# Preparing an LSTM-like recurrence's weights: which engine centres, scales and splits them

**Trace summary.** How to read it: one execution, slowest core, us unless ns; L and a number is a source line. 1 busy time by engine, 2 the same in 40 slices (tenths; PEclk the granted TensorE clock), 3 DMA queues, 4 the chain that set the end, 5 groups by cost and what they waited for, 6 DMA issues and landing times.

```text
span 578.3 us, 26616 instructions; the slowest of 8 cores (572.8 to 578.3 us)
## 1 busy us (share of the span) xinstructions
PE 513.2 (89%) x11041; PEld 438.1 (76%) x11041; DVE 465.3 (80%) x1694; ACT 351.3 (61%) x908; POOL 339.0 (59%) x401
## 2 busy tenths in 40 slices
PE   0498756899999999999999999999998899999993
PEld 0265434678888888888888888888888899999993
DVE  1888589888888888888888888888976688778775
ACT  0589545566766666676666667666675455554552
POOL 6156446987888888788878888887884100000000
PEclk9999977999999999999999999999999999999997
DMA  5930000000000000000000000000000121111111
GB/s 100 229 112 2 2 0 1 2 3 3 4 3 2 3 5 4 2 4 3 3 3 4 3 2 5 4 3 3 3 4 3 30 58 40 31 31 38 33 31 31
DMA packets 13005, 12.28 MB, mean 21 GB/s; under 512 B 2705, under 2 KB 12882, under 8 KB 12882
## 3 DMA queue, kind: packets, MB, share of 16 engines
q1 hardware_dynamic: 12450, 10.53, 8.2%
q10 hardware_dynamic: 432, 0.02, 0.0%
HBM read 6.34 MB, written 4.19 MB: 18 GB/s over the span
## 4 chain that ended last, share of the span: by engine, by line
PE 71%; DVE 10%; ACT 7%; issue 5%; POOL 4%; DMA 2%; ACTq 1%; DVEq 0%; POOLq 0%
PE bank L1203 11%; PE bank L1217 10%; PE bank L1196 9%; PE bank L1131 8%; PE bank L1118 8%; PE bank L1271 6%; PE bank L1142 5%; PE bank L1150 3%; PE bank L1299 3%; POOL probs_lo L379 2%; DVE chunk_max L545 2%; PE bank L1061 2%; PE bank L1165 2%; DMA bqk_raw<-in_L_conv_bk_dram 2%; ACT g_n L904 2%
## 5 line engine op out<-in xcount | busy, mean ns | idle before, releaser
L379 POOL TENSOR_TENSOR probs_lo<-probs 128x512 f16<-128x512 f32 x256 | 264.3, 1057 | 63.2 <-ACT probs L926 62.8
L545 DVE TENSOR_REDUCE chunk_max<-bank 128x1 f32<-128x512 f32 x256 | 174.9, 685 | 27.5 <-PE bank L1118 19.6
L926 ACT ACTIVATE probs<-bank 128x512 f32<-128x512 f32 x256 | 150.8, 591 | 19.1 <-PE bank L1131 18.1
L1118 PE MATMUL bank<-keys,queries 128*128 128x512 f16 x256 | 99.7, 390 | 4.4 <-DVE chunk_max L545 3.3
L1131 PE MATMUL bank<-queries,keys 128*128 128x128 f16 x1024 | 100.9, 222 | 2.0 <-ACT queries L920 1.0
L1217 PE MATMUL bank<-l_hi,U_lo 128*128 128x64 f16 x696 | 79.2, 193 | 0.0
L1217 PE MATMUL bank<-l_lo,U_hi 128*128 128x64 f16 x696 | 79.2, 193 | 0.0
L1217 PE MATMUL bank<-l_hi,U_hi 128*128 128x64 f16 x696 | 79.2, 193 | 0.0
L1217 PEld LDWEIGHTS bank<-l_lo,U_hi 128*128 128x128 f16 x696 | 62.6, 98 | 19.8
L1142 PE MATMUL bank<-vals,probs 128*128 128x66 f16 x1024 | 75.1, 196 | 0.2 <-ACT mix_q L930 0.2
L1131 PEld LDWEIGHTS bank<-queries,keys 128*128 128x128 f16 x1024 | 61.1, 98 | 9.1 <-ACT probs L926 6.4
(11 more groups left out here) (211 smaller groups left out, 1426.9 us busy)
## 6 DMA issues: line engine op xcount, KB each, us to landing
x_all<-in_x_dram SPq DMA_DIRECT2D x16, 256.0 KB, 9.8
out_dram<-y_out SPq DMA_DIRECT2D x64, 64.0 KB, 2.1
V_raw<-in_L_ffn_V_i_dram SPq DMA_DIRECT2D x1, 256.0 KB, 9.3
U_raw<-in_L_ffn_U_i_dram SPq DMA_DIRECT2D x1, 256.0 KB, 9.1
V_raw<-in_L_ffn_V_c_dram SPq DMA_DIRECT2D x1, 256.0 KB, 8.3
U_raw<-in_L_ffn_U_c_dram SPq DMA_DIRECT2D x1, 256.0 KB, 8.5
V_raw<-in_L_ffn_V_o_dram SPq DMA_DIRECT2D x1, 256.0 KB, 7.7
U_raw<-in_L_ffn_U_o_dram SPq DMA_DIRECT2D x1, 256.0 KB, 7.3
```

The costliest lines, as they stand in the source:

```text
L379: pool.tensor_tensor(probs_lo[:, k % PARTS, :], probs[:, k % FULL, :], probs_top[:, k % FULL, :], ALU.subtract).then_inc(low_done, 1)
L545: V.tensor_reduce(chunk_max[:, c:c + 1], peak_bank(u, c)[:, :], AX.X, ALU.max).then_inc(peak_read, 1)
L926: A.activation(probs[:, k % FULL, :], score_ps[k % 2][:, :], ACT.Exp, bias=LN_SHIFT, scale=score_scale).then_inc(exp_done, 1)
L1118: E.matmul(peak_bank(u, c)[:, :], queries[:, u * P:(u + 1) * P], keys[:, c * CH:(c + 1) * CH], start=True, stop=True).then_inc(peak_scored, 1)
```

**Starting point.**

| | before |
|---|---|
| median time of three runs | 578.93 us |
| time of the profiled execution | 580.05 us |
| span of its slowest core | 578.3 us (cores 572.8 to 578.3) |
| busy in the span: PE, DVE, ACT, POOL | 89%, 80%, 61%, 59% |
| first score of the slots (line 1131) | 75.2 us |
| granted TensorE clock, 71 to 79 us, 84 to 90 us, after 104 us | 0.60, 0.69, 1.00 |

**Computes.**

```python
def _L0_conv_ref(x, Wq, bq, Wk, bk, Wv, bv, Wo, bo):   # on the channel-normalised x
    q = relu(x @ Wq + bq); k = relu(x @ Wk + bk); v = relu(x @ Wv + bv)   # (4096, 32) each
    out = softmax(q @ k.T) @ v
    return relu(out @ Wo + bo)

def _L0_ffn_ref(x, U_i, V_i, b_i, U_f, V_f, b_f, U_c, V_c, b_c, U_o, V_o, b_o):
    # along the 4096 tokens; xi, xg, xo = x @ U + b
    def step(carry, xs):
        h, c = carry
        i_t = sigmoid(xi_t + h @ V_i)
        g_t = tanh(xg_t + h @ V_c)
        o_t = sigmoid(xo_t + h @ V_o)
        c_new = h * c + i_t * g_t
        h_new = o_t * tanh(c_new)
        return ((h_new, c_new), h_new)

x = x + _L0_conv_ref(_ln_c(x), ...)
t = _to_tokens(x)
t = t + _L0_ffn_ref(_ln_t(t), ...)      # _ln_t normalises each token over its 256 channels
```

**Change tried.** PE adds b/256 to the negated column means of U by one more product (a row of 1/256 against the bias row). ACT copies the result from PSUM to SBUF. GpSimd, not DVE, adds it to U, in three gates; the bias is now loaded as one row and no longer scaled or broadcast by DMA. ACT scales U itself, once into the fp16 high part and once into PSUM, where DVE scaled it with the bias. GpSimd, not DVE, forms V's low parts, from a scaled copy that ACT now writes to an SBUF tile free by then. The shift of the tokens, 1 before, becomes 2 over the power of two in the scale of U, held per partition. DVE keeps the peaks of U (now behind GpSimd's centring), the factors and U's low parts.

```diff
--- before.py
+++ after.py
@@ -55,8 +55,8 @@
     HIGH_LAG, MIX_LAG = 2, 2
     FULL, PARTS = 5, 5
 
-    HIGH_V_AT, HIGH_U_AT = ((0, 1), (0, 4), (0, 6)), ((1, 1), (1, 2), (1, 3))
-    TOKEN_SHIFT = 1.0
+    HIGH_V_AT, HIGH_U_AT = ((0, 1), (0, 4), (0, 6)), ((1, 1), (1, 2), (1, 4))
+    LOW_V_AT, LOW_U_AT = ((0, 2), (0, 5), (0, 7)), ((1, 2), (1, 4), (1, 6))
     LEAD = 4
     WHEN = {'copy_mix': 2, 'turn_mix': 3, 'copy_turned': 4, 'project': 4, 'row_sums': 4, 'attended': 5, 'stats': 6, 'roots': 7, 'norm': 9, 'turn_tokens': 10, 'high': 11, 'low': 10, 'turn_max': 6, 'row': 6, 'added': 5, 'root': 7, 'shifted': 7}
     STEP = {'state': 2, 'gates': 3, 'cell': 3, 'tanh': 5, 'hidden': 5, 'cell_sum': 4, 'hidden_lo': 5, 'state_lo': 2, 'state_o': 2}
@@ -88,7 +88,8 @@
         V_raw, U_raw = sb("V_raw", [P, KC, 3, C]), sb("U_raw", [P, KC, 3, C])
         V_hi, V_lo = sb("V_hi", [P, KC, 3 * C], h16), sb("V_lo", [P, KC, 3 * C], h16)
         U_hi, U_lo = sb("U_hi", [P, KC, 3 * C], h16), sb("U_lo", [P, KC, 3 * C], h16)
-        bias_raw = sb("bias_raw", [P, 3, C])
+        bias_row, bias_share, U_shift = sb("bias_row", [1, 3, C]), sb("bias_share", [1, P]), sb("U_shift", [P, 3 * C])
+        token_shift = sb("token_shift", [P, 1])
         mean_of = sb("mean_of", [P, P])
         W_raw = sb("W_raw", [P, KC, 3, D])
         Wq_hi, Wq_lo = sb("Wq_hi", [P, KC, QK], h16), sb("Wq_lo", [P, KC, QK], h16)
@@ -154,7 +155,8 @@
         peaks_ready, tops_turned, tops_spread, tops_back, var_scaled, wo_ready, conv_ready = (
             sem("peaks_ready"), sem("tops_turned"), sem("tops_spread"), sem("tops_back"), sem("var_scaled"), sem("wo_ready"), sem("conv_ready"))
         V_high, U_high, low_parts_done, edge_rows = sem("V_high"), sem("U_high"), sem("low_parts_done"), sem("edge_rows")
-        means_ready, U_scaled = sem("means_ready"), sem("U_scaled")
+        means_ready, means_copied, U_centred, U_factors, V_low = (
+            sem("means_ready"), sem("means_copied"), sem("U_centred"), sem("U_factors"), sem("V_low"))
         x_loaded = [sem(f"x_loaded{g}") for g in range(GROUPS)]
         g_stats, g_rstd_ready, g_shifted, g_normed, g_turned, g_hi_done, g_lo_done = (
             sem("g_stats"), sem("g_rstd_ready"), sem("g_shifted"), sem("g_normed"), sem("g_turned"),
@@ -187,9 +189,13 @@
         h_done, h_turned, y_ready, y_stored = sem("h_done"), sem("h_turned"), sem("y_ready"), [sem("y_stored_even"), sem("y_stored_odd")]
         gap_ready, gap_turned, flag_ready, gap_chain = sem("gap_ready"), sem("gap_turned"), sem("flag_ready"), sem("gap_chain")
 
-        def scaled_part(k):
-
-            return z_step[k % 2][:, 0:2 * C].rearrange("p (c n) -> p c n", c=KC)
+        def scaled_U(g):
+
+            return z_step[g % 2][:, 0:2 * C].rearrange("p (c n) -> p c n", c=KC)
+
+        def scaled_V(g):
+
+            return g_n[:, :, :, :].rearrange("p a j n -> p (a j) n")[:, KC * g:KC * (g + 1), :]
 
         def wait(eng, s, value):
 
@@ -274,7 +280,7 @@
             for g, (v, u, b) in enumerate(((V_i, U_i, b_i), (V_c, U_c, b_c), (V_o, U_o, b_o))):
                 sp.dma_start(V_raw[:, :, g, :], v.rearrange("(k p) n -> p k n", p=P)).then_inc(l_loaded, 16)
                 sp.dma_start(U_raw[:, :, g, :], u.rearrange("(k p) n -> p k n", p=P)).then_inc(l_loaded, 16)
-                sp.dma_start(bias_raw[:, g, :], b.rearrange("(a n) -> a n", a=1).broadcast_to((P, C))).then_inc(l_loaded, 16)
+                sp.dma_start(bias_row[:, g, :], b.rearrange("(a n) -> a n", a=1)).then_inc(l_loaded, 16)
 
             sp.wait_ge(const_ready, 1)
             for r in range(2):
@@ -337,6 +343,7 @@
             pool.memset(vals[:, :, D:VW], 1.0)
             pool.memset(vals[:, :, VW + D:2 * VW], 0.0)
             pool.memset(max_cols[:, :], 0.0)
+            pool.memset(bias_share[:, :], 1.0 / C)
             pool.memset(mean_of[:, :], -1.0 / C).then_inc(ident_ready, 1)
             pool.wait_ge(ident_ready, 4)
             pool.memset(queries[QK:P, :], 0.0)
@@ -351,6 +358,20 @@
                     low_row(queries, g_qf, 1, g_queries, g_queries_low, t)
 
 
+            def centre_inputs():
+                pool.wait_ge(means_copied, 1)
+                pool.wait_ge(l_loaded, 16 * 9)
+                for g in range(3):
+                    shift = U_shift[:, g * C:(g + 1) * C].unsqueeze(1).broadcast_to((P, KC, C))
+                    pool.tensor_tensor(U_raw[:, :, g, :], U_raw[:, :, g, :], shift, ALU.add).then_inc(U_centred, 1)
+
+            centre_inputs()
+
+            def low_V(g):
+                pool.wait_ge(V_high, g + 1)
+                cols = slice(g * C, (g + 1) * C)
+                pool.tensor_tensor(V_lo[:, :, cols], scaled_V(g), V_hi[:, :, cols], ALU.subtract).then_inc(V_low, 1)
+
             def span_roots():
                 pool.wait_ge(span_ready, 1)
                 pool.tensor_tensor(inv_r[:, :], span[:, :], minus_half[:, 0:1], ALU.pow).then_inc(roots_ready, 1)
@@ -381,6 +402,8 @@
             def slot(u, c):
                 if u < TILES:
                     low_weights(u, c)
+                if (u, c) in LOW_V_AT:
+                    low_V(LOW_V_AT.index((u, c)))
                 for a in token_at("roots", u, c):
                     scaled_variance(a)
                 for a in token_at("root", u, c):
@@ -462,18 +485,10 @@
             halves = (0.5, 1.0, 0.5)
 
             def state_peaks(g):
+                dve.wait_ge(U_centred, g + 1)
                 last = V.tensor_reduce(l_peaks[:, g:g + 1], U_raw[:, :, g, :], AX.XY, ALU.max, apply_absolute_value=True)
                 if g == 2:
                     last.then_inc(peaks_ready, 1)
-
-            def centre_inputs():
-                dve.wait_ge(means_ready, 1)
-                first_two = U_raw[:, :, 0:2, :].rearrange("p k g n -> p k (g n)")
-                V.tensor_tensor(first_two, z_step[0][:, :].unsqueeze(1).broadcast_to((P, KC, 2 * C)), first_two, ALU.add)
-                V.tensor_tensor(U_raw[:, :, 2, :], z_step[1][:, 0:C].unsqueeze(1).broadcast_to((P, KC, C)), U_raw[:, :, 2, :], ALU.add)
-                for g, half in enumerate(halves):
-                    last = V.tensor_scalar(bias_raw[:, g, :], bias_raw[:, g, :], half * Z / C / TOKEN_SHIFT, None, ALU.mult)
-                link(last)
 
             def spans():
                 dve.wait_ge(tops_back, 2)
@@ -483,26 +498,17 @@
             def factors():
                 dve.wait_ge(roots_ready, 1)
                 link(V.tensor_scalar(inv_r[:, :].bitcast(i32), inv_r[:, :].bitcast(i32), 0x7F800000, None, ALU.bitwise_and))
-                V.tensor_scalar(var_by[:, :], inv_r[:, :], inv_r[:, :], 1.0 / 16, ALU.mult, ALU.mult).then_inc(var_scaled, 1)
+                V.tensor_scalar(var_by[:, :], inv_r[:, :], inv_r[:, :], 1.0 / 4, ALU.mult, ALU.mult).then_inc(var_scaled, 1)
                 for g, half in enumerate(halves):
-                    last = V.tensor_scalar(U_by[:, g:g + 1], inv_r[:, :], half * Z / 4, None, ALU.mult)
-                link(last)
-
-            def scaled_U(g):
-
-                dve.wait_ge(low_parts_done, g + 2)
-                bias = bias_raw[:, g, :].unsqueeze(1).broadcast_to((P, KC, C))
-                V.scalar_tensor_tensor(scaled_part(3 + g), U_raw[:, :, g, :], U_by[:, g:g + 1], bias, ALU.mult, ALU.add).then_inc(U_scaled, 1)
-
-            def low_V(g):
-                dve.wait_ge(V_high, g + 1)
-                cols = slice(g * C, (g + 1) * C)
-                V.tensor_tensor(V_lo[:, :, cols], scaled_part(g), V_hi[:, :, cols], ALU.subtract).then_inc(low_parts_done, 1)
+                    last = V.tensor_scalar(U_by[:, g:g + 1], inv_r[:, :], half * Z / 2, None, ALU.mult)
+                last.then_inc(U_factors, 1)
+                link(V.reciprocal(token_shift[:, :], inv_r[:, :]))
+                link(V.tensor_scalar(token_shift[:, :], token_shift[:, :], 2.0, None, ALU.mult))
 
             def low_U(g):
                 dve.wait_ge(U_high, g + 1)
                 cols = slice(g * C, (g + 1) * C)
-                V.tensor_tensor(U_lo[:, :, cols], scaled_part(3 + g), U_hi[:, :, cols], ALU.subtract).then_inc(low_parts_done, 1)
+                V.tensor_tensor(U_lo[:, :, cols], scaled_U(g), U_hi[:, :, cols], ALU.subtract).then_inc(low_parts_done, 1)
 
             def first_state():
                 V.memset(hc[:, :, :], 0.0).then_inc(first.hc_ready, 1)
@@ -520,22 +526,10 @@
                     spread_tops(misc, 3, 2)
                     spans()
                     scale_out_bias()
-                if (u, c) == (0, 4):
-                    low_V(0)
                 if (u, c) == (0, 6):
                     factors()
-                    low_V(1)
-                    scaled_U(0)
-                if (u, c) == (0, 7):
-                    low_V(2)
-                    scaled_U(1)
-                if (u, c) == (1, 1):
-                    low_U(0)
-                    scaled_U(2)
-                if (u, c) == (1, 4):
-                    low_U(1)
-                if (u, c) == (1, 6):
```

(36 more changed lines are left out.)

**After the run.** The edit hardly moved the run time (-0.36%).

| | before | after |
|---|---|---|
| median time | 579.58 us (22 runs) | 577.22 us (22 runs) |
| ratio, with its 95% interval | | 0.9964 (0.9952 to 0.9976) |
| spans of the cores, profiled run | 572.8 to 578.3 us | 570.6 to 575.3 us |

A forecast was written before the change was run, and what follows sets the result against it. The prediction took DVE to bound the kernel where the change acts; about 2.0 us ahead of the slots plus 3 of 5.5 us in the first 16 slots made 5 us, 578.9 - 5 = 574 us; predicted 574.2 us, 571.0 to 578.0 us.

The forecast's parts named there:

- the forecast 5 us: Whole kernel: about 2.0 us gained ahead of the slots plus 3 us counted from the first 16 slots.
- DVE as the limit of the first slots: First 16 slots: DVE bounds the kernel; its load falls by 5.5 us, of which 3 us count as gain.
- What took the rest of those 5.5 us: First 16 slots: GpSimd becomes nearly as tight as DVE, 21.3 us of some 28 us, with PE's clock at 0.78.
- PE's low clock: Slower case: GpSimd's added work makes PE idle longer at low clock, cancelling 5 us; 580.5 us, slower given 0.04.
- 2.0 us gained ahead of the slots: Ahead of the slots: 2.4 us of centring and bias scaling leave DVE, less 0.3 to 0.4 us on PE.
- The mis-sized term: PE's mean products ahead of the slots: two more add 0.7 us, 0.3 to 0.4 us reaching tile 0's maxima.
- GpSimd's centring free: Ahead of the first exponential: GpSimd's three centrings fit, as it has nothing else to do; no cost counted.
- The lead lasts to the end: Behind slot 16: order and loads are the old ones, so the 5 us lead should last to the end.

**Why the prediction was wrong.**

The main cause of the gain is the work taken from DVE inside the first two tiles of the attention: there the changed kernel gained 2.95 us in the median of the cores. The main causes why only about 2.1 of the forecast 5 us arrived are two costs ahead of the slots, which cancel the 2.0 us forecast there, and 0.9 us lost once, about 98 us into the slots.

**DVE as the limit of the first slots: right.** The prediction read DVE at 6.93 of 7.00 us there, took 5.5 us of load from it in the first 16 slots and counted 3 us of gain, since GpSimd would become nearly as tight. DVE was busy 6.84 to 6.93 of 7.00 us there in all eight cores. The max row of tile 2, ScalarE's copy of that tile's row maxima into the queries, came 25.39 us behind the first exponential before, and 22.44 us after. With V's three low parts put back on DVE, and ScalarE waiting for them as before, it came at 24.27 us, and the ratio to the kernel before rose from 0.9964 to 0.9991 (0.9981 to 1.0001). That the 3 us were hit so closely is in part luck: they were an estimate, and the cores gained 1.8 to 3.0 us.

**What took the rest of those 5.5 us: only partly right.** GpSimd is indeed busy 6.00 of 6.00 us from 84 to 90 us in seven of the eight cores, and V's low parts take 1.15 us each on it. PE's low clock the prediction named, but priced it only within its 3 us; ScalarE it did not name here. Both stand in the chain of waits of the slowest core after the change: PE at 5.89 of 6.00 us from 84 to 90 us with a granted clock of 0.66, that is largely at 1.2 GHz rather than 2.4 GHz; and ScalarE, whose two scalings of each gate's U (mean 0.72 and 0.69 us) stand between the exponentials, with 6.26 of 7.00 us busy. The cores, which run one program, show that the course of the clock counts: the five with a granted clock of 0.50 from 71 to 79 us all reached the max row of tile 2 at 22.44 us, the three with 0.57, 0.71 and 0.79 only at 23.62, 23.06 and 23.01 us. So more clock at the start of the tiles went with a later end of tile 2, not an earlier one; why, no run shows. No run took PE's clock or ScalarE's scalings away, so how the remaining 2.5 us divide among the three stays open.

**2.0 us gained ahead of the slots: wrong, and the main miss.** The prediction took 2.4 us of centring on DVE as gained and set against it 0.3 to 0.4 us of longer mean products on PE. The 2.4 us did go. But from the first mean product of U's columns on PE to the first exponential it takes 9.8 us instead of 9.7 us, for two reasons.

- The mis-sized term is PE's. The trace row of these products before the change, "x8" with 2.83 us, was read as eight products, so that two more would cost 0.7 us. The program has four products there, and the trace records each fp32 product twice; the two added ones are four records more, 1.12 and 0.69 us. The last two scores of tile 0 stand behind all of them, so the start of the first of these moved from 2.7 to 4.6 us behind the first mean product. Without the two bias products the changed kernel needs 8.1 us instead of 9.8 us for the stretch, and its ratio to the kernel before is 0.9926 instead of 0.9964. So taking them out gives back 1.7 us, about the whole advance that was forecast there.
- The prediction called GpSimd's centring free, as GpSimd has nothing else to do then. But DVE's last instruction for the maxima of tile 0, max_cols, falls into it and waits for the centring under way: it takes 0.54 to 0.76 us in the eight cores instead of 0.16 us. With the centring begun only behind that instruction, it took 0.16 us and the stretch 9.2 us instead of 9.8 us. The sum closes: -2.4 us of DVE's work, +1.9 us of later scores and +0.6 us of the hold are +0.1 us, as measured. Without the products the hold was longer, 0.89 us, which is why only 1.7 of their 1.9 us came back.

The Trainium skill, page "SBUF — State Buffer", section "Who interferes with whom", says that a DVE instruction with two SBUF inputs contends with a GpSimd instruction that reads SBUF, that the shared ports are an exclusive lock, and that the order of issue decides who blocks. The traces agree: max_cols reads two SBUF tiles, GpSimd's operation reads SBUF, and max_cols, the later of the two, ends within 0.03 us of it, at tile 0 in all eight cores (73.20 and 73.18 us in the slowest) and at tile 9 (173.74 and 173.72 us).

**The lead lasts to the end: wrong by 0.9 us.** The prediction let the lead stand behind slot 16, as order and loads are the old ones there. The lead at the max rows is 2.9 us up to tile 8 and 1.9 us at tile 9. At tile 9 a DVE instruction starts 0.19 us late, in all eight cores; the next but one then no longer fits in the gap between two subtractions of GpSimd and waits 0.75 us. With nine one-column memsets added at the start of DVE's program, and nothing else changed, the tile took 11.3 us instead of 12.2 us and the lead stayed at 2.6 us. With V's low parts back on DVE, three instructions more, tile 9 took 11.3 us and tile 5 took 12.1 us instead of 11.2 us, again behind a late start and a hold. With the token shift as a constant the long tile stayed at tile 9, as it did in the two other kernels that leave DVE's program as it is. So these 0.9 us hang on where an instruction lies in the program, not on the work that was moved.

What delays it, the trace suggests but does not prove. It also holds the DMA packets by which instructions are fetched, of 16 KB and of 8 KB, without saying for which engine. In all 40 cores of the five kernels with a late start, a packet of 8 KB starts 0.6 to 1.0 us behind it, and the two places of the late start, in tile 9 and in tile 5, lie 128 DVE records apart in the program. In the kernel before and in the one with nine memsets, no 8 KB packet starts within 3.7 us of the maximum of tile 9. Not every such packet costs time: in the changed kernel one comes in tile 5 too, where that place lies behind the short instructions of the maximum, and nothing is lost. The Trainium skill, page "Runtime: NRT & Kernel Launch", section "Instruction fetch mechanics", says that an engine's instructions are fetched ahead in blocks of 256 and that a crossing is mostly hidden; a crossing that is not fully hidden would fit these runs, here with places 128 records apart.

From tile 9 to tile 31 the median core lost nothing (248.15 us, before 248.19 us), and with the token shift as a constant it was 248.14 us, so the longer token operations cost nothing there. Two of the eight cores took 248.4 us; with them the lead of the median core goes from 1.9 to 1.7 us. Why those two are slower stays open.

**What to carry to other kernels.**

When work moves from the limiting engine to a free one, ask for each receiver which instruction on the path stands behind it in the same program, and what it shares with that path: here PE's two added products and GpSimd's "free" centring stood in front of the first exponential, and took back all that DVE had given there. Count products in the source and records in the trace before scaling a row by "one more": fp32 products appear here as two records each. Where a small DVE instruction fits into a gap between GpSimd's operations, treat that gap as a place that can be lost: a shift of 0.2 us cost 0.9 us, and nine idle instructions in another place gave it back. And where the cores of one run differ, read more than the slowest: here PE was full in two cores and GpSimd in seven.

**What the runs showed of the hardware that was not expected.**

- A value per partition costs time against a constant: ScalarE's shift by it took 475 ns instead of 383 ns on 128x256, DVE's scalar_tensor_tensor 484 ns instead of 424 ns. From tile 9 to tile 31 the time did not fall when both were shortened again (248.14 against 248.15 us).
- DVE's max_cols on one column took 158 to 160 ns alone and up to 915 ns, in one kernel up to 936 ns, beside a GpSimd operation of 1.04 us.
- PE's granted clock differs among the cores in one execution (0.50 to 0.79 from 71 to 79 us after the change) where PE has long waits, while from 104 us until about 565 us it is 1.00 in all. In the last 8 us or so it is 0.50 in all.
- Four kernels with the same order of DVE instructions and one with three DVE instructions more lost 0.9 us at tile 9 or at tile 5, each time behind a start that came 0.16 to 0.19 us late with a fetch of 8 KB of instructions 0.6 to 1.0 us behind it.
